# Two expert mixtures: half or all of the down products taken from fp16 splits to fp32

### What does this kernel compute?

```python
x = norm(x + attention0(x))                    # one head, rotary
x = norm(x + cross_attention0(x, ctx))         # 16 heads
# mixture 0: 8 experts, all used, hidden width 512
x = x + attention(x)
gates = softmax(x @ Wg + bg)
hmid = relu(einsum('bsh,ehd->bsed', x, W1) + b1)
eout = einsum('bsed,edh->bseh', hmid, W2) + b2
x = norm(x_in + x + einsum('bse,bseh->bsh', gates, eout))
x = norm(x + attention1(x))
x = norm(x + cross_attention1(x, ctx))         # with its own two norms
# mixture 1: 8 experts, hidden width 256, two of them weighted per token
for e in range(8):
    h = silu(x @ w_gate[e].T) * (x @ w_up[e].T)
    out = out + dense_w[:, e:e+1] * (h @ w_down[e].T)
x = norm(x + out)
```

### What was edited?

In mixture 0, the chunks with an even place in the order are "halved": hi and lo as before, `prod3` for the down product. The chunks with an odd place have neither half: ScalarE writes only their fp32 form, and the down product is one fp32 matmul for each tile. `column` permutes the four chunks of an expert (0, 2, 1, 3), so that the two split ones come from the first 256 columns of the expert's weights, and only these are loaded as hi and split. In mixture 1 all down products are fp32: ScalarE's copy to fp16 and POOL's difference go, and the down weights are neither loaded as fp16 nor split. The differences that are left, 16, are all made by POOL. The splits of mixture 1's weights alternate between gate and up. All up products stay as they were.

```diff
-        by_vector = [(0, n) for n in range(0, E * D0, 2)] + [(1, n) for n in range(E * F1)]
-        lo_by_vector = [(0, n) for n in range(3, E * D0, 4)]
+        halved = [(0, n) for n in range(0, E * D0, 2)]
+        by_vector = halved + [(1, n) for n in range(E * F1)]
...
+        def column(f, n):
+
+            return n if f else n // D0 * D0 + (0, 2, 1, 3)[n % D0]
...
@@ TensorE, mixture
-                        at = down + c * D
-                        pe.wait_ge(*wmix_lo.after(at // PART))
-                        pe.wait_ge(*lo_after((f, c)))
+                        at = down + column(f, c) * D
+                        opens, closes = c % inner == 0, c % inner == inner - 1
+                        if (f, c) in lo_done.value:
+                            pe.wait_ge(*wmix_lo.after(at // PART))
+                            pe.wait_ge(*lo_done.after((f, c)))
+                        else:
+                            pe.wait_ge(wmix32_in[at // LOAD], 16)
+                            pe.wait_ge(*h32_after((f, c)))
                         for i in range(TILES):
-                            last = prod3(y_bank(f, e)[:, i * P:(i + 1) * P], lambda h: h16[:, c % HIDDEN, h, i * P:(i + 1) * P], lambda h: wmix[:, h, at:at + D],
-                                         first=c % inner == 0 and i == 0, last=c % inner == inner - 1, check=True)
+                            own = slice(i * P, (i + 1) * P)
+                            if (f, c) in lo_done.value:
+                                last = prod3(y_bank(f, e)[:, own], lambda h: h16[:, c % HIDDEN, h, own], lambda h: wmix[:, h, at:at + D],
+                                             first=opens and i == 0, last=closes, check=True)
+                            else:
+                                last = mm(y_bank(f, e)[:, own], h32[:, c % HIDDEN, own], wmix32[:, at:at + D], start=opens and i == 0, stop=closes,
+                                          skip_group_check=True)
...
@@ ScalarE, mixture 0
-                    go(h16[:, n % HIDDEN, 0], up_bank(n)[:, 0:TOKENS], ACT.Relu, bias=bias).then_inc(*hi_done.done(c))
-                    if c in h32_by_scalar.value:
-                        if n >= HIDDEN:
-                            act.wait_ge(*lo_after((0, n - HIDDEN)))
+                    if c in hi_done.value:
+                        go(h16[:, n % HIDDEN, 0], up_bank(n)[:, 0:TOKENS], ACT.Relu, bias=bias).then_inc(*hi_done.done(c))
+                    else:
                         go(h32[:, n % HIDDEN], up_bank(n)[:, 0:TOKENS], ACT.Relu, bias=bias).then_inc(*h32_by_scalar.done(c))
...
@@ ScalarE, mixture 1
-                    if n >= 1:
-                        c = (1, n - 1)
-                        act.wait_ge(*h32_by_vector.after(c))
-                        if n - 1 >= HIDDEN:
-                            act.wait_ge(*used_after((1, n - 1 - HIDDEN)))
-                        go(h16[:, (n - 1) % HIDDEN, 0], h32[:, (n - 1) % HIDDEN], ACT.Copy).then_inc(*hi_done.done(c))
...
@@ VectorE, mixture 0
-                    if c in lo_by_v.value:
-                        dve.wait_ge(*hi_done.after(c))
-                        dve.wait_ge(*h32_after(c))
-                        tt(h16[:, n % HIDDEN, 1], h32[:, n % HIDDEN], h16[:, n % HIDDEN, 0], ALU.subtract).then_inc(*lo_by_v.done(c))
...
@@ POOL
             def split(n):
-                at = slice(n * PART, (n + 1) * PART)
+                down = W_DN0 // PART <= n < W_GA1 // PART
+                at = slice(n * PART, n * PART + (PART // 2 if down else PART))
...
-                pool.dma_start(wmix[:, 0, n * LOAD:(n + 1) * LOAD], t["wmix"][:, n * LOAD:(n + 1) * LOAD]).then_inc(wmix_hi_in[n], 16)
+                into, of = (x[:, n * LOAD:(n + 1) * LOAD].rearrange("p (e k) -> p e k", k=PART) for x in (wmix[:, 0], t["wmix"]))
+                half_of = PART // 2 if W_DN0 // LOAD <= n < W_GA1 // LOAD else PART
+                pool.dma_start(into[:, :, 0:half_of], of[:, :, 0:half_of]).then_inc(wmix_hi_in[n], 16)
...
             for n in range(E * D0):
-                if (0, n) in lo_by_pool.value:
+                if (0, n) in lo_done.value:
                     lo(0, n)
...
-            for n in range(E * F1):
-                lo(1, n)
```

More of the change, by code:

```diff
@@ L252, in build @@
         loads = [0, 2, 1, 3] + list(range(W_GA1 // LOAD, W_MIX // LOAD))
-        parts = [x for e in range(E) for x in (W_UP0 // PART + e, W_DN0 // PART + e)] + list(range(W_GA1 // PART, W_MIX // PART))
+        hi_loads = [n for n in loads if n < W_DN1 // LOAD]
+        parts = ([x for e in range(E) for x in (W_UP0 // PART + e, W_DN0 // PART + e)]
+                 + [x for c in range((W_UP1 - W_GA1) // PART) for x in (W_GA1 // PART + c, W_UP1 // PART + c)])
         wmix32_in = [sem(f"wmix32_in{n}") for n in loads]
-        wmix_hi_in = [sem(f"wmix_hi_in{n}") for n in loads]
+        wmix_hi_in = {n: sem(f"wmix_hi_in{n}") for n in hi_loads}
         filled, rotated, masked, idle_filled = sem("filled"), sem("rotated"), sem("masked"), sem("idle_filled")
@@ L271, in build @@
         h32_by_scalar = Signal(sem("hidden_by_scalar"), [c for c in chunks if c not in by_vector])
-        hi_done = Signal(sem("hidden_hi"), chunks)
-        lo_by_v = Signal(sem("hidden_lo_by_vector"), lo_by_vector)
-        lo_by_pool = Signal(sem("hidden_lo_by_pool"), [c for c in chunks if c not in lo_by_vector])
+        hi_done = Signal(sem("hidden_hi"), halved)
+        lo_done = Signal(sem("hidden_lo"), halved)
         h_used = Signal(sem("hidden_used"), [(f, n) for f, n in chunks if (n + 1) % INNER[f]])
@@ L284, in h32_after @@
             return (h32_by_vector if c in h32_by_vector.value else h32_by_scalar).after(c)
-        def lo_after(c):
-            return (lo_by_v if c in lo_by_v.value else lo_by_pool).after(c)
+        def column(f, n):
+            return n if f else n // D0 * D0 + (0, 2, 1, 3)[n % D0]
         def used_after(c):
@@ L594, in mixture @@
                         if n >= RING:
[L596 to L600, removed]
+                            pe.wait_ge(*h32_after((f, n - RING)))
                         ups = (W_GA1, W_UP1) if f else (W_UP0,)
                         for k, first in enumerate(ups):
-                            at = first + n * D
+                            at = first + column(f, n) * D
                             pe.wait_ge(*wmix_lo.after(at // PART))
@@ L756, in mixture0 @@
                     c = (0, n)
-                    bias = cols[:, C_B1 + n:C_B1 + n + 1]
+                    bias = cols[:, C_B1 + column(0, n):C_B1 + column(0, n) + 1]
                     act.wait_ge(*up_full.after(c))
@@ L769, in mixture1 @@
             def mixture1():
[L770 to L776, removed]
+                for n in range(E * F1):
+                    c = (1, n)
+                    act.wait_ge(*up_full.after(c))
+                    if n >= HIDDEN:
+                        act.wait_ge(*used_after((1, n - HIDDEN)))
+                    go(h32[:, n % HIDDEN], up_bank(n)[:, 0:TOKENS], ACT.Silu).then_inc(*silu_done.done(c))
                     if n == 4:
@@ L991, in mixture0 @@
                     if c in h32_by_vector.value:
-                        bias = cols[:, C_B1 + n:C_B1 + n + 1]
+                        bias = cols[:, C_B1 + column(0, n):C_B1 + column(0, n) + 1]
                         dve.wait_ge(*hi_done.after(c))
                         if n >= HIDDEN:
-                            dve.wait_ge(*lo_after((0, n - HIDDEN)))
+                            dve.wait_ge(*used_after((0, n - HIDDEN)))
                         v.tensor_scalar(h32[:, n % HIDDEN], up_bank(n)[:, 0:TOKENS], bias, 0.0, ALU.add, ALU.max).then_inc(*h32_by_vector.done(c))
-                    if c in lo_by_v.value:
-                        dve.wait_ge(*hi_done.after(c))
-                        dve.wait_ge(*h32_after(c))
-                        tt(h16[:, n % HIDDEN, 1], h32[:, n % HIDDEN], h16[:, n % HIDDEN, 0], ALU.subtract).then_inc(*lo_by_v.done(c))
                     if n >= LAG and (n - LAG) % inner == inner - 1:
@@ L1170, in lo @@
                 pool.wait_ge(*h32_after(c))
-                g.tensor_tensor(h16[:, n % HIDDEN, 1], h32[:, n % HIDDEN], h16[:, n % HIDDEN, 0], ALU.subtract).then_inc(*lo_by_pool.done(c))
+                g.tensor_tensor(h16[:, n % HIDDEN, 1], h32[:, n % HIDDEN], h16[:, n % HIDDEN, 0], ALU.subtract).then_inc(*lo_done.done(c))
             def load_hi(n):
-                pool.dma_start(wmix[:, 0, n * LOAD:(n + 1) * LOAD], t["wmix"][:, n * LOAD:(n + 1) * LOAD]).then_inc(wmix_hi_in[n], 16)
+                into, of = (x[:, n * LOAD:(n + 1) * LOAD].rearrange("p (e k) -> p e k", k=PART) for x in (wmix[:, 0], t["wmix"]))
+                half_of = PART // 2 if W_DN0 // LOAD <= n < W_GA1 // LOAD else PART
+                pool.dma_start(into[:, :, 0:half_of], of[:, :, 0:half_of]).then_inc(wmix_hi_in[n], 16)
             for m in range(3):
@@ L1196, in _ @@
             first = W_GA1 // LOAD
-            for n in loads[:first]:
```

(3 more changed lines are left out.)

### What does the profiler show before the change?

One profiled execution on the slowest core, in us unless ns is written; L12 is line 12 of the kernel. 1 busy time (PEld: TensorE's weight loads), 2 busy tenths in 40 slices (PEclk: granted clock), 3 DMA queues, 4 the chain that ended last, 5 costly groups with the idle time before them and its releaser, 6 DMA issues.

```text
span 138.1 us, 3235 instructions; the slowest of 8 cores (135.9 to 138.1 us)
## 1 busy us (share of the span) xinstructions
PE 120.7 (87%) x1151; PEld 85.1 (62%) x1151; DVE 89.7 (65%) x272; ACT 72.5 (52%) x211; POOL 74.9 (54%) x107
## 2 busy tenths in 40 slices
PE   6199999999999789999995999999995969999940
PEld 1077544687566568878771768766782428888920
DVE  0053786754472896576868694466848868899773
ACT  3012424772443867987743867247781525765710
POOL 8200780309999968568689999200003331664733
PEclk9999999999999999999999999999999999988885
DMA  3999999999999998000000000000000000000001
GB/s 70 212 303 297 348 268 260 255 249 183 176 172 228 261 310 323 24 0 5 0 5 0 2 2 5 0 0 5 0 0 0 5 0 0 0 0 0 7 0 38
DMA packets 3343, 13.85 MB, mean 100 GB/s; under 512 B 504, under 2 KB 896, under 8 KB 2432
## 3 DMA queue, kind: packets, MB, share of 16 engines
q1 hardware_dynamic: 1744, 8.16, 18.2%
q0 software_dynamic: 1008, 3.67, 16.1%
q10 hardware_dynamic: 576, 1.81, 4.7%
HBM read 17.19 MB, written 0.13 MB: 125 GB/s over the span
## 4 chain that ended last, share of the span: by engine, by line
PE 60%; DVE 19%; issue 5%; ACT 5%; POOL 4%; DMA 4%; POOLq 1%; DVEq 0%; ACTq 0%
PE bank_a L378 5%; DMA head<-in_head 4%; PE bank_b L493 4%; PE bank_x L371 3%; PE bank_c L368 3%; PE bank_a L479 3%; PE bank_a L368 3%; POOL rstd L1165 3%; PE bank_b L479 3%; PE bank_x L372 2%; PE bank_x L373 2%; PE bank_a L405 2%; DVE stats L808 2%; PE bank_x L368 2%; PE bank_b L373 2%
## 5 line engine op out<-in xcount | busy, mean ns | idle before, releaser
L1156 POOL TENSOR_TENSOR wmix<-wmix 128x512 f16<-128x512 f32 x28 | 31.5, 1163 | 9.8 <-DMA wmix<-in_wmix 9.8
L1171 POOL TENSOR_TENSOR h<-h 128x256 f16<-128x256 f32 x40 | 26.9, 692 | 16.8 <-ACT h L785 9.6
L378 PE MATMUL bank_a<-idle 128*128 128x512 f16 x95 | 30.1, 399 | 1.2 <-DVE idle L1129 1.2
L1165 POOL TENSOR_TENSOR rstd<-ve,half 128x1 f32<-128x1 f32 x8 | 4.6, 571 | 23.8 <-DVE ve L818 23.7
L371 PE MATMUL bank_x<-wmix,h 128*128 128x128 f16 x80 | 15.6, 221 | 1.3 <-POOL h L1171 1.0
L373 PE MATMUL bank_x<-wmix,h 128*128 128x128 f16 x80 | 15.7, 222 | 0.0
L372 PE MATMUL bank_x<-wmix,h 128*128 128x128 f16 x80 | 15.6, 222 | 0.0
L378 PEld LDWEIGHTS bank_a<-idle 128*128 128x128 f16 x95 | 9.7, 110 | 7.2 <-DVE idle L1129 1.2
L371 PEld LDWEIGHTS bank_x<-wmix,h 128*128 128x128 f16 x80 | 7.9, 98 | 4.6 <-issue 3.7
L371 PE MATMUL bank_a<-x,wmix 128*128 128x256 f16 x32 | 9.0, 281 | 1.2 <-ACT h L761 1.2
L761 ACT ACTIVATE h<-bank_b,head 128x256 f16<-128x256 f32 x16 | 7.6, 475 | 4.4 <-PE bank_b L373 3.9
(11 more groups left out here) (223 smaller groups left out, 323.3 us busy)
## 6 DMA issues: line engine op xcount, KB each, us to landing
wmix<-in_wmix SPq DMA_DIRECT2D x7, 1024.0 KB, 17.2
wmix<-in_wmix POOLq DMA_DIRECT2D x7, 512.0 KB, 23.2
watt<-in_watt ACTq DMA_DIRECT2D x1, 900.0 KB, 16.3
watt<-in_watt ACTq DMA_DIRECT2D x1, 584.0 KB, 11.2
head<-in_head SPq DMA_DIRECT2D x1, 287.5 KB, 5.6
watt<-in_watt ACTq DMA_DIRECT2D x1, 256.0 KB, 6.1
watt<-in_watt SPq DMA_DIRECT2D x1, 256.0 KB, 9.4
cs<-in_ctx SPq DMA_DIRECT2D x1, 128.0 KB, 6.3
```

The costliest lines, as they stand in the source:

```text
L378: mm(banks[x][i][:], idle[:, 0:P], idle[:], start=True, stop=True)
L1156: g.tensor_tensor(wmix[:, 1, at], wmix32[:, at], wmix[:, 0, at], ALU.subtract).then_inc(*wmix_lo.done(n))
L1165: g.tensor_tensor(rstd[:, i], ve[:, i], half[:], ALU.pow).then_inc(*pool_did[i].done(name))
L1171: g.tensor_tensor(h16[:, n % HIDDEN, 1], h32[:, n % HIDDEN], h16[:, n % HIDDEN, 0], ALU.subtract).then_inc(*lo_by_pool.done(c))
```

### How long did it take before?

| what | value |
|---|---|
| median of 3 runs | 140.19 us (139.85 to 140.54) |
| the profiled execution's own time | 140.09 us |
| its span (slowest core, core 6) | 138.1 us |
| spans of the cores | 135.9 to 138.1 us, granted clock 0.961 to 0.993 |
| busy: PE, DVE, ACT, POOL | 120.7 (87%), 89.7, 72.5, 74.9 us |
| mixture 0, core 6 | first up product 45.91 us, end of the last down product 72.22 us |
| mixture 1, core 6 | first up product 114.24 us; last weighing starts 133.15 us |
| POOL weight splits | x28, 31.5 us, 1163 ns each |
| POOL hidden lo halves | x40, 26.9 us, 692 ns each |
| VectorE hidden lo halves | x8, 5.3 us |
| waits before TensorE loads weights in mixture 0 with no releaser shown ("issue") | 3.3 us, 10 times |

### What was predicted before the run?

The prediction took TensorE to set the pace in both mixtures, with waits around it in mixture 0. Mixture 0 -1.7, mixture 1 +1.1 and fewer splits -0.4 summed to -1.0 us: 139.2 us, range 137.4 to 141.4.

### What happened to the run time?

New time over old: 0.987, so faster.

The changed kernel takes 138.38 us (138.16 to 138.76, 4 runs) against 140.31 us (139.85 to 140.54, 4 runs) for the kernel before, run beside it. The ratio is 0.987, with an interval of 0.984 to 0.990: 1.9 us faster. Ratios here leave out executions in which a die or the whole kernel ran noticeably slow, while medians keep them, so the two can differ a little. The profiled execution took 138.16 us, with a span of 136.3 us in its slowest core, again core 6, at a granted clock of 0.996.

The account below looks back on a forecast made before the run.

Parts of the forecast that it names:

- An fp32 product takes TensorE 0.22 us: Down products: two fp32 products take 0.44 us, six fp16 ones 0.33 us, so 0.11 us more per chunk at full clock.
- The start of mixture 0 gives back 1.0 us: Start of mixture 0: half-wide down splits end sooner, freeing VectorE's gate operation and TensorE's wait; 1.0 us saved.
- the 4 to 5 us that were forecast: Start of mixture 0: how much sooner POOL's splits would end with down splits half as wide.
- Sixteen dearer chunks (+1.8 us): Mixture 0: sixteen down chunks in fp32 add 1.8 us of TensorE work.
- waits that go (-2.5 us): Mixture 0: with fewer ScalarE passes and POOL and VectorE differences, recurring waits of about 2.5 us should mostly go.
- Mixture 1 gets 1.1 us longer: Mixture 1: dearer fp32 chunks add 2.0 us, waits gone from the tail return 0.9 us; net +1.1 us.
- 2.0 us for dearer products: Mixture 1: eleven chunks at clock 0.81 add 0.135 us each, the first five 0.11 us; +2.0 us.
- 0.9 us at the stage's end: Mixture 1's tail: the last chunk skips the fp16 copy and POOL's difference, whose waits come to 0.9 us.
- The row I built on: Profile row of the slowest core in mixture 1: TensorE busy 5.00 of 5 us at granted clock 0.81.
- The clock: Mixture 1: eleven of sixteen chunks were priced at a granted clock of 0.81, 0.135 us more each.
- Fewer splits after mixture 0 give 0.4 us: After mixture 0: fewer POOL splits beside VectorE, perhaps -0.4 us.
- -1.7 + 1.1 - 0.4: Forecast sum: mixture 0 -1.7 us, mixture 1 +1.1 us, fewer POOL splits after mixture 0 -0.4 us; total -1.0 us.

Follow-up runs that it names:

- the first four experiments: Changed kernel edited: mixture 0's part alone, 0.990; mixture 1's part alone, 0.996; mixture 1 with fp16 matmuls on stand-in operands, 0.978; copy and difference back, 0.995 of kernel before.

### Why was the prediction right on the time and wrong on mixture 1?

The prediction was 139.2 us, 1.0 us faster. Measured were 138.38 us against 140.31 us, 1.9 us faster, inside the range but nearly twice the gain that was forecast. The main cause of the gain is mixture 0's start, where POOL now ends its weight splits before VectorE comes to its gate operations: with mixture 0's part changed alone, the kernel was 1.0% faster, and with mixture 0's down weights loaded and split in full again, mixture 0's stage went from 26.4 to 27.5 us in the mean of the cores, as long as in the kernel before (27.3 us). That is read from the stages; the time of that kernel, 0.988 of the kernel before, doesn't tell it from the changed one. Mixture 1's part adds 0.4 us, and one VectorE operation after mixture 0 another 0.3 us. Together 0.9 + 0.4 + 0.3, about 1.6 us at equal clocks. The two parts alone, 1.0% and 0.4% faster, make up the 1.3% of the whole.

- *An fp32 product takes TensorE 0.22 us, so a changed chunk costs 0.11 us more.* Right: the four records of a changed chunk take 0.45 us in the chain, against 0.33 us for the six fp16 matmuls. The Trainium skill, "FP8 and Floating Point Precision", section "TensorE Precision Notes", says that true fp32 makes four passes through the array; four times the 0.055 us between fp16 matmuls of 128 columns in this trace is 0.22 us, so the trace agrees.
- *The start of mixture 0 gives back 1.0 us, because POOL's splits end sooner and VectorE's gate operation beside them is slow.* Right, in mechanism and, for the slowest core, in size: there the first read-out comes 1.97 us after VectorE began its last work on the tokens, where it was 2.99 us. POOL finished at 45.30 us, 2.8 us sooner, not the 4 to 5 us that were forecast, and that was enough. The operation handles 8 columns; it takes 0.23 us without a split beside it and 0.50 or 1.01 us with one, and ends within 0.05 us of the split's end. The Trainium skill, "SBUF — State Buffer", section "SBUF: two separate sides", describes it as an exclusive lock on a port pair that POOL and VectorE share, held for a whole instruction; these ends agree. What it was worth differs by core, though: where only the first of the two gate operations had met a split, mixture 0's stage went from 26.8 to 26.3 us, where both had, from 27.4 or more.
- *Sixteen dearer chunks (+1.8 us) against waits that go (-2.5 us): -0.7 us in the body of mixture 0.* Too much. In the slowest core, from the first read-out (48.12 and 47.99 us) to the end of mixture 0 (72.95 and 72.72 us), it is 0.1 us. With full splits put back and the body as changed, cores whose gate operations were held alike took 26.5 us against 26.8 us before, and 27.3 us against 27.4 us. So the work added and the waits removed nearly cancel, and 0.1 to 0.3 us is left of the 0.7 us.
- *Mixture 1 gets 1.1 us longer, since TensorE is solid there at a clock of 0.81.* This is the step that failed: 2.0 us for dearer products less 0.9 us at the stage's end. With mixture 1's part changed alone, its stage took 19.0 us in every core, against 19.4 us before at full clock. The row I built on was of a core at 0.81, where TensorE was busy for 5.00 of 5 us; in a core of the same execution at full clock it was busy for 4.73 of 5 us, so there were gaps that the slower clock had filled. With three fp16 matmuls on stand-in operands that were in place for long, and no halves made, the stage took 17.7 us, so 1.7 us of its 19.4 us went with the chain of ScalarE's copy and POOL's difference. The dearer products cost 0.4 us with that chain kept (19.8 us), not 2.0 us, and dropping the chain gives 0.8 us (19.0 us), close to the 0.9 us forecast. What the changed stage takes at 0.81, the clock that the forecast assumed, was never measured.
- *The clock.* I carried 0.81 into the changed kernel. It didn't come: all its cores had full clock there, which made the slowest core's last stage shorter again; in the kernel before, the 0.81 cost that stage 0.8 us (20.2 against 19.4 us). My next theory, that dense fp16 matmuls call the 0.81 and fp32 ones don't, fell as well: fp16 matmuls without any gap, on the stand-in operands, kept full clock, and so did the kernel before in another execution. Nor was it common: the six cores at 0.81 had mean clocks of 0.961 to 0.974, and of the 200 core means in the 25 executions of the kernel before beside the first four experiments, three lie below 0.974. Why six of eight cores dropped in one execution stays open, and so does how often it happens.
- *Fewer splits after mixture 0 give 0.4 us.* The size was close (0.3 us), the reason wrong. With mixture 1's part alone, which has the fewer splits, the stage was as long as before; with mixture 0's part alone, where all twelve splits of mixture 1's weights are made, it was shorter. It is one addition, 0.78 us before and 0.44 us after, that ends 0.14 to 0.15 us after a POOL operation, which now comes sooner. With full splits put back it took 0.44 us as well, so the width of the splits isn't behind it.

The total came into the range although the sum did not hold: -1.7 + 1.1 - 0.4 was forecast, and about -0.9 - 0.4 - 0.3 happened at equal clocks. Two errors of opposite sign, 0.8 us in mixture 0 and 1.5 us in mixture 1, partly cancelled, and that is luck.

### What carries over to other kernels?

Before pricing extra TensorE work in a stage that looks solid, look at the same stage in a core at full clock: a lower clock hides waits, and work that only fills waits is cheap (here 0.4 us of stage for 1.8 us of work). A split of an operand into halves can cost more than its matmuls: here the making of the halves held the last stage back by 1.7 us, and a product that is a third dearer but needs none came out ahead. When POOL streams long operations, small VectorE operations on a critical chain pay for whole POOL instructions, so end the stream before the chain begins.

### What did the runs show of the hardware?

A VectorE operation on 8 columns took 0.23 us alone and up to 1.01 us beside a POOL operation of 1.15 us, and ended with it; a reciprocal of one column took 0.15 to 0.17 us in the same stretches and wasn't held. The granted clock of 0.81 came in one profiled execution of the kernel before, in six of eight cores and from about 119 us on, and in none of the seven other profiles, though in several of these TensorE was busy without a gap through the same stretch.
